# A fused transformer-style layer on eight cores: the rotary table made on chip, a re-ordered start, and early maxima by halves of the keys

## The chip, the cores and the metric

The kernel runs on the 8 cores of one Trainium2 chip, one program on every core, with no exchange between cores. The time is that of the slowest core of one launch, in microseconds (us). Each core has TensorE (PE, matrix products), VectorE (DVE), ScalarE (ACT), GpSimd (POOL) and SyncE (SP, which here only issues DMAs).

## The reference

The input x has 2048 rows of 128 values. Four residual steps follow each other:

```python
x = x + attn_a(layernorm(x))      # 16 heads of 8, rotary q and k, all 2048 keys, full softmax
x = x + ffn(layernorm(x))         # each row mixed with the row before it, sigmoid(r) * (relu(k)^2 @ Wv)
x = x + attn_b(layernorm(x))      # attention between the 16 heads of one row
x = x + ffn(layernorm(x))
# attn_a:
q, k = rope(x @ Wq + bq), rope(x @ Wk + bk)      # rope(t) = t * cos + swap(t) * sin
p = softmax(q @ k.T / sqrt(8)); out = p @ (x @ Wv + bv); out = out @ Wp + bp
```

Only the keys, the values and `attn_a` need the whole sequence. Each core owns 256 rows (its queries), and has the sequence rolled so that its own rows come first. It computes keys and values of all 2048 rows itself, and two rows ahead of its own ("halo") for the mixing with the row before.

## The kernel before, in words

**Start.** x comes in four chunks of 512 rows (`load_x`, L372), the rotary table `trig` (cosine and signed sine, 128 x 4096 float32, 2 MB) in four further DMAs behind them (L382). For each chunk DVE takes statistics (L761, L767, L774, L776), ACT the root (`deviation`, L539), POOL normalises (L427; chunk 0 is halved between DVE, L852, and ACT, L587), PE transposes (`turn_chunk`, L1130), ACT copies the result to `xnT` (`copy_turned`, L543), PE forms keys and swapped keys (`keys`, L1138 and L1139), and DVE applies the rotation (`rope_k`): two products that read PSUM and `trig` and write SBUF tiles (L785, L789), and a sum of the two (L792) into `kf`. Queries likewise (L1143, L1144, L797 to L802).

**Splitting.** Scores are formed in bfloat16 from three-part sums: `kf` is split into high, middle and low parts. ACT casts the high part (L553) and the middle part (L557), POOL subtracts (L438, L442), for the last chunk DVE does (L835, L840). The parts are stacked into rows of `kst`: for heads 0 and 1 by PE (`gather_k`, L1180, with ACT's copy `fill_k`, L577), for heads 2 to 15 by DMAs (`stack_k`, L360) which SP and POOL issue once all four chunks are split.

**Maxima.** The row maximum of each head comes first: 64 items, 4 per head (2 halves n of the keys by 2 query tiles qt), each a pair of PE matmuls (`max_scores`, L1282) into one of two pairs of PSUM banks and one DVE reduction over 1024 columns (`take_max`, L899). After 4 items `join_max` (L906) gives `nmax` of the head. An item needs the one two before it to have been taken. Items 0 and 1 (head 0, first half) run before the values are finished; `gather_k` for the second half and for head 1, and `values` 2 and 3, stand between items 1 and 2 in PE's queue, with the halo scores (L1206) and 6 idle matmuls (`busy`, L1119).

**Main loop.** `pe_order` writes out PE's order. From item LEAD = 6 on a quantum of scores follows each maximum: `fold` (L1300, L1303) puts the negated maximum into the queries, ACT copies it (L642), PE forms scores (L1318) and ACT takes the exponential (L651, 128 of them), PE multiplies with the values (L1335). The ring of 3 PSUM banks for scores needs all values copied and all four `fill_k` done. The rest, from 140 us on, is one chain through the other three steps of the reference.

**Idle matmuls** of zeros on `acc_sb` stand at the start (WARM_UP = 14), behind the halo scores, and behind items 3 to 5.

Of the kernel before, what the change touches and what calls it, by code (L numbers as in the profile page):

```python
# [13 lines left out]
F32 = mybir.dt.float32  # L14
BF16 = mybir.dt.bfloat16
# [29 lines left out]
WARM_UP, WARM_WAIT, WARM_START = 14, 5, (6, 3)  # L45
# [38 lines left out]

STACK_JOBS = ((0, 0), (1, 0), (0, 1), (1, 1))
STACK_BANKS = (6, 0, 1, 0)
V_BANKS = (2, 3, 2, 3)
# [3 lines left out]

LEAD = PER_HEAD + 2
# [12 lines left out]
def pe_order():  # L105
# [11 lines left out]
    for i in range(QUANTA + LEAD + 1):  # L117
        q = i - LEAD
        h, j = divmod(q, PER_HEAD)
        scores = [("score", h, 2 * j), ("score", h, 2 * j + 1)] if 0 <= q < QUANTA else []  # L120
        if q == 0:

            order += scores
            scores = []
        if i < MAX_ITEMS:
            order.append(("max", i))
        if j == PER_HEAD - 1 and -1 <= q < QUANTA - 1:
            order.append(("fold", h + 1))
        order += scores
# [16 lines left out]
def build(nc, x_in, xh_in, trig_in, w_early_in, w_late_in, cols_in, const_in, dmask_in, ones_in, sel_in, out):  # L146
    with ExitStack() as ctx:
# [22 lines left out]
        trig = early[:, 0:2 * S].rearrange("p (c k t) -> p c k t", c=CHUNKS, k=2)  # L170
        xn = early[:, 2 * S:3 * S].rearrange("p (n d) -> p n d", n=TILES)
# [57 lines left out]
        def in_xnT(n):  # L229
# [36 lines left out]
        trig_loaded = [sem(f"trig_loaded_{c}") for c in range(CHUNKS)]  # L266
# [17 lines left out]
        (k_high, k_rest, k_mid, k_low, q_high, q_rest, q_mid, q_low) = map(sem, (  # L284
            "k_high", "k_rest", "k_mid", "k_low", "q_high", "q_rest", "q_mid", "q_low"))
# [43 lines left out]

        def parts_of(part, c):  # L330
            return k_parts[:, part, c % HALVES, c // HALVES, :]
# [36 lines left out]
        def _(sp):  # L368
            x_rows = x_in.rearrange("(c n p) d -> c p n d", c=CHUNKS, p=P)

            def load_x(c):
                sp.dma_start(x[:, c * TPC:(c + 1) * TPC, :], x_rows[c]).then_inc(x_loaded[c], 16)  # L372

            load_x(0)
            sp.dma_start(const[:], const_in).then_inc(const_loaded, 16)
# [5 lines left out]
            for c in range(CHUNKS):  # L381
                sp.dma_start(trig[:, c], trig_in[:, c]).then_inc(trig_loaded[c], 16)  # L382

            sp.dma_start(stack_sel[:].bitcast(F32), sel_in).then_inc(sel_loaded, 16)
            for a, b in HALF_ROWS:
                sp.dma_start(kst[a:a + MPARTS, PE_STACKED:].rearrange("p n t -> p (n t)").bitcast(F32),
                             ones_in).then_inc(rows_filled, 16)

# [11 lines left out]
            sp.wait_ge(k_low, CHUNKS)  # L400
            for h in range(PE_STACKED, H):
                stack_k(sp, h, 1)
            sp.dma_start(w_late[:].rearrange("p k n -> p (k n)"), w_late_in).then_inc(late_loaded, 16)
            sp.dma_start(dmask[:].rearrange("p k n -> p (k n)"), dmask_in).then_inc(late_loaded, 16)
            sp.dma_start(xh[:], xh_in).then_inc(xh_loaded, 16)
# [7 lines left out]
        def _(pool):  # L413
# [7 lines left out]
            pool.memset(qst[:, PE_STACKED:, :].rearrange("p h t -> p (h t)").bitcast(F32), 0.0).then_inc(filled, 1)  # L421


            for c in range(1, CHUNKS):
                pool.wait_ge(shift_ready, c + 1)
                for n in range(c * TPC, (c + 1) * TPC):
# [1185 lines left out]
```

## Time and profile before

| | us |
|---|---|
| median of 3 runs | 187.31 (186.47 to 187.5) |
| the profiled execution's own time | 186.99 |
| span of its slowest core (core 0), first to last instruction | 185.2 |
| outside the span | 1.79 |
| spans of the other seven cores | 179.5 to 181.2 |

Busy time on core 0: PE 161.8 us (87%), DVE 130.9 (71%), ACT 114.9 (62%), POOL 60.8 (33%). PE's busy time counts idle matmuls as well, and matmuls at half clock. Spans of the cores and the clock that TensorE was granted are shown core by core; the page and the traces below are of core 0 where no other core is named.

### The profile page before, as it was taken

The page shows a single profiled execution, that of the slowest core. Times are in us where ns is not written, and L with a number is a line of the kernel's source. Part 1 is how long each engine was busy: PE and PEld are TensorE (multiplying, and loading weights), DVE is VectorE, ACT ScalarE, POOL GpSimd, SP SyncE. Part 2 cuts the span into 40 slices and gives each one's busy share as a digit, 9 for nine tenths or more (in the row PEclk, how much of TensorE's full clock was granted, in tenths as well). Part 3 has the DMA queues.
Part 4 walks back from the last instruction along what each step waited for, and adds up shares of the span by engine and source line. Part 5 has one row for each costly group of instructions (what it writes and reads, how often), then busy time and mean ns, then how long its engine had stood idle before and what let it go on. Part 6 is the DMA issues. An engine that isn't in the chain of part 4 may idle for free.

```text
span 185.2 us, 3609 instructions; the slowest of 8 cores (179.5 to 185.2 us)
## 1 busy us (share of the span) xinstructions
PE 161.8 (87%) x1333; PEld 74.8 (40%) x1333; DVE 130.9 (71%) x237; ACT 114.9 (62%) x240; POOL 60.8 (33%) x130
## 2 busy tenths in 40 slices
PE   7489859989868999999999999999887897987883
PEld 2146336722332333343433333333333473576542
DVE  1646999712997897989797997997302456999642
ACT  3222447314597898979889898998974754314151
POOL 8737455160444044532556544120110002110000
PEclk9957996558996999999999999999999999999999
DMA  4995003353444446202222012000000000000000
GB/s 132 224 239 199 30 16 85 96 61 50 55 69 68 60 69 210 20 5 21 25 21 21 11 14 25 2 5 0 0 4 0 0 4 0 0 0 0 4 0 28
DMA packets 6804, 8.67 MB, mean 47 GB/s; under 512 B 1934, under 2 KB 4768, under 8 KB 6784
## 3 DMA queue, kind: packets, MB, share of 16 engines
q1 hardware_dynamic: 5220, 7.07, 16.2%
q0 software_dynamic: 1568, 1.38, 6.6%
q8 instruction: 11, 0.18, 0.4%
q14 instruction: 5, 0.04, 0.1%
HBM read 5.37 MB, written 0.33 MB: 31 GB/s over the span
## 4 chain that ended last, share of the span: by engine, by line
PE 56%; DVE 17%; ACT 13%; DMA 7%; issue 5%; SPq 2%; DVEq 0%
PE psum L1335 17%; PE psum L1318 10%; PE psum L1282 9%; DMA probs<-in_trig 7%; ACT probs L651 6%; PE psum L1154 3%; PE psum L1119 3%; ACT L534 2%; DVE kf L792 2%; PE psum L1344 2%; PE psum L1300 2%; DVE probs L785 2%; DVE probs L789 1%; DVE probs L1040 1%; DVE probs L1024 1%
## 5 line engine op out<-in xcount | busy, mean ns | idle before, releaser
L899 DVE TENSOR_REDUCE mpart<-psum 128x1 f32<-128x1024 f32 x64 | 75.6, 1218 | 10.1 <-PE psum L1282 9.9
L651 ACT ACTIVATE probs<-psum 128x512 f32<-128x512 f32 x128 | 69.6, 596 | 8.0 <-PE psum L1318 5.5
L1335 PE MATMUL psum<-probs,v 128*32 128x256 f32 x512 | 40.9, 397 | 0.0
L1318 PE MATMUL psum<-qmx,kst 50*128 50x256 bf16 x256 | 25.3, 273 | 3.4 <-ACT probs L651 2.3
L1282 PE MATMUL psum<-kst,qst 50*128 50x512 bf16 x128 | 25.6, 399 | 0.3 <-ACT kst L577 0.2
L360 POOL DMA_DIRECT2D kst<-k_parts x42 | 24.4, 590 | 4.3 <-DVE k_parts L840 4.1
L459 POOL CAST nmax_p<-nmax 128x4 bf16<-128x4 f32 x16 | 3.2, 202 | 54.2 <-DVE nmax L906 54.2
L1282 PEld LDWEIGHTS psum<-kst,qst 50*128 50x128 bf16 x128 | 6.2, 93 | 24.7 <-issue 20.4
L1335 PEld LDWEIGHTS psum<-probs,v 128*32 128x32 f32 x512 | 10.9, 109 | 12.6 <-issue 11.3
L1318 PEld LDWEIGHTS psum<-qmx,kst 50*128 50x128 bf16 x256 | 9.6, 94 | 14.0 <-ACT probs L651 8.8
L1119 PE MATMUL psum<-acc_sb 128*128 128x512 bf16 x29 | 10.6, 524 | 1.2 <-DVE acc_sb L842 1.2
L534 ACT ACT_TABLE_LOAD x8 | 10.3, 1283 | 0.8 <-PEq L1606 0.7
L1402 PE MATMUL psum<-kst 114*128 114x512 bf16 x36 | 9.5, 380 | 0.2
L642 ACT CAST qmx<-psum 114x256 bf16<-114x256 f32 x16 | 6.0, 373 | 4.8 <-PE psum L1303 4.3
L761 DVE BATCH_NORM_STATS2 stats<-x 128x6 f32<-128x128 f32 x16 | 3.5, 281 | 7.4 <-DMA x<-in_x 7.4
L1505 PE MATMUL psum<-probs,const 128*128 128x128 f32 x48 | 6.4, 284 | 2.2 <-DVE probs L1046 1.7
L912 DVE RECIPROCAL o_rden<-o_sum 128x4 f32<-128x4 f32 x7 | 1.2, 177 | 8.6 <-POOL o_sum L468 8.6
L1154 PE MATMUL psum<-w_early,xnT 128*128 128x128 f32 x32 | 7.0, 398 | 0.2 <-DVE probs L789 0.2
L1505 PEld LDWEIGHTS psum<-probs,const 128*128 128x128 f32 x48 | 5.7, 191 | 3.1 <-DVE probs L1046 2.0
L1138 PE MATMUL psum<-xnT,w_early 128*128 128x512 f32 x8 | 5.3, 752 | 1.8 <-DVE probs L789 0.9
L1154 PEld LDWEIGHTS psum<-w_early,xnT 128*128 128x128 f32 x32 | 6.2, 295 | 1.6 <-issue 1.2
L427 POOL TENSOR_SCALAR probs<-x,rstd,shift 128x128 f32<-128x128 f32 x12 | 5.2, 450 | 4.8 <-DVE shift L776 4.8
(202 smaller groups left out, 211.6 us busy)
## 6 DMA issues: line engine op xcount, KB each, us to landing
probs<-in_trig SPq DMA_DIRECT2D x4, 512.0 KB, 12.4
x<-in_x SPq DMA_DIRECT2D x4, 256.0 KB, 6.0
w_late<-in_w_late SPq DMA_DIRECT2D x1, 832.0 KB, 5.5
kst<-k_parts SPq DMA_DIRECT2D x14, 48.0 KB
kst<-k_parts POOLq DMA_DIRECT2D x14, 48.0 KB, 2.6
kst<-k_parts SPq DMA_DIRECT2D x14, 32.0 KB
kst<-k_parts POOLq DMA_DIRECT2D x14, 32.0 KB, 2.7
qst<-q_scratch SPq DMA_DIRECT2D x2, 168.0 KB
```

The lines of the kernel that those rows point to most:

```text
L360: queue.dma_start(kst[a + first:a + first + n * HD, h, :], k_parts[h * HD:(h + 1) * HD, part, half].rearrange("r n t -> r (n t)").unsqueez ...
L534: act.activation(warm[:, n:n + 1], eps[:], func)
L642: act.copy(qmx[0:ALL_ROWS, h % 2, :], psum[0:ALL_ROWS, n % SLOTS, 0:OWN]).then_inc(ring_taken, 1)
L651: act.activation(probs[:, (h // 2) % 2, h % 2, KT_ITEM * g:KT_ITEM * (g + 1), :].rearrange("p t n -> p (t n)"), bank(n % SLOTS), ACT.Exp, ...
L899: dve.tensor_reduce(mpart[:, h % 2, r % QT, r // QT:r // QT + 1], max_banks(i), AX_X, ALU.max).then_inc(max_taken, 1)
L1119: pe.matmul(to, warm_rows[:, 0:to.shape[0]], warm_rows[:], start=True, stop=True)
L1154: last = pe.matmul(bank(V_BANKS[c])[:, i * P:(i + 1) * P], xnT[:, at:at + P], w_early[:, WV, :], start=True, stop=True)
L1282: last = pe.matmul(max_banks(i)[:, half * CHUNK:(half + 1) * CHUNK], qst[a:b, h, qt * P:(qt + 1) * P], kst[a:b, h, n * CHUNK:(n + 1) * CHU ...
L1318: last = pe.matmul(bank((first + half) % SLOTS)[:, k * OWN:(k + 1) * OWN], kst[a:b, h, t * P:(t + 1) * P], qmx[a:b, h % 2, :], start=True, ...
L1335: last = pe.matmul(acc_strips(pair)[STRIP * s:STRIP * (s + 1), :], v32[:, t, 2 * pair + e, :], probs[:, pair % 2, e, t, :], start=(it == 0 ...
L1402: pe.matmul(bank(7), kst[0:ALL_ROWS, 1, 0:P], kst[0:ALL_ROWS, 1, 0:CHUNK], start=True, stop=True)
L1505: last = pe.matmul(bank(4 if t == 0 else 3, 0, P), ident, prod[:, 2 + t, g * P:(g + 1) * P], start=(g == 0), stop=(g == HV_SLICES - 1))
```

## The change

What it does, part by part:

- **Table.** Instead of `trig` a table of 24 rows comes in (4 frequencies by cosine and sine, by three bfloat16 parts, 2048 columns, with two selection matrices ahead of them: 24 x 2304 bfloat16, 0.11 MB), second on SP's queue. PE makes each chunk of `trig` from it by 2 matmuls (`trig_chunk`), ACT copies 1024 columns from PSUM (`copy_trig`). Chunks 2 and 3 use banks 6 and 7, which queries and values need afterwards.
- **x** is laid out by the host so that each partition of a chunk is one line of 2 KB instead of four of 512 B. `w_late`, `dmask` and `xh` are loaded ahead of the query and key DMAs, not behind them.
- **Normalising.** Chunk 0: three tiles on DVE, one on POOL. Chunks 1 to 3: two tiles on POOL and two on ACT.
- **Rotation.** The second product writes a PSUM bank in place, and the sum reads it there. DVE splits chunk 2 where it split chunk 3, POOL chunks 0, 1 and 3.
- **PE order.** trig, turns, keys and queries interleaved; `values` 0 and 1 come between the keys, all values use bank 6, so each waits for the copy of the one before. The table load of the exponential moves from behind the last `fill_k` to the middle of the start.
- **Maxima.** Heads 0 and 1 are taken by halves: (0, n=0), (1, n=0), (0, n=1), (1, n=1). `gather_k` (1,0) and `values` 3 stand behind item 0, `gather_k` (0,1) ahead of item 4, (1,1) behind item 5; halo scores behind item 5. Two idle matmuls precede items 2 to 10. The first scores come at items 7, 8 and 9 (1, 1 and 2 quanta), from item 10 on as before.

The diff, cut:

```diff
-WARM_UP, WARM_WAIT, WARM_START = 14, 5, (6, 3)
+WARM_UP, WARM_TURN, WARM_KEYS, WARM_MAX = 9, 3, 2, 2
+TRIG_BANKS = (4, 6, 6, 6)
-STACK_BANKS = (6, 0, 1, 0)
-V_BANKS = (2, 3, 2, 3)
+STACK_BANKS = (0, 1, 0, 1)
+V_BANK = 6
+MAX_SEQ = [(h, n, qt) for n in range(2) for h in range(PE_STACKED) for qt in range(QT)]
+MAX_SEQ += [(h, n, qt) for h in range(PE_STACKED, H) for n in range(2) for qt in range(QT)]
-HALO_EARLY = {1: ("halo scores",), 2: ("halo max",), LEAD - 1: ("halo spread",)}
-HALO_AT = {1: ("halo turn",), 20: ("halo v",), 28: ("halo out",), 36: ("halo proj",)}
+FIRST_SCORES = {LEAD + 1: (0,), LEAD + 2: (1,), LEAD + 3: (2, 3)}
+HALO_EARLY = {5: ("halo scores",), 7: ("halo max",), 9: ("halo spread",)}
+HALO_AT = {4: ("halo turn",), 20: ("halo v",), 28: ("halo out",), 36: ("halo proj",)}
...
+        def rope_at(c):
+            return work[:, c % 2, :], bank(4 + c % 2)
...
# SP
             load_x(0)
+            sp.dma_start(table.bitcast(F32), table_in).then_inc(table_loaded, 16)
...
-            for c in range(CHUNKS):
-                sp.dma_start(trig[:, c], trig_in[:, c]).then_inc(trig_loaded[c], 16)
...
# ACT
+            def copy_trig(c):
+                act.wait_ge(trig_ready, c + 1)
+                act.copy(trig[:, c].rearrange("p k t -> p (k t)"),
+                         psum[:, TRIG_BANKS[c]:TRIG_BANKS[c] + 2, :].rearrange("p k t -> p (k t)")).then_inc(trig_copied, 1)
...
             deviation(0)
+            copy_trig(0)
+            copy_trig(1)
+            copy_turned(0)
             deviation(1)
+            copy_trig(2)
+            normalise(1)
             deviation(2)
+            copy_trig(3)
+            copy_turned(1)
+            normalise(2)
             deviation(3)
+            k_high_part(0)
             copy_turned(2)
+            normalise(3)
+            preload(1, ACT.Exp)
             q_high_part()
             k_mid_part(0)
+            copy_turned(3)
+            copy_v(0)
+            q_mid_part()
             k_high_part(1)
+            k_high_part(2)
             k_mid_part(1)
+            copy_v(1)
+            k_mid_part(2)
             fill_q()
             fill_k(0, 0)
             k_high_part(3)
+            copy_v(2)
+            fill_k(1, 0)
             k_mid_part(3)
             copy_v(3)
             fill_k(0, 1)
             fill_k(1, 1)
-            preload(1, ACT.Exp)
# PE
+            def trig_chunk(c):
+                if c >= 2:
+                    pe.wait_ge(trig_copied, c)
+                for k in range(2):
+                    last = pe.matmul(bank(TRIG_BANKS[c] + k), table[:, k * P:(k + 1) * P],
+                                     table[:, 2 * P + c * CHUNK:2 * P + (c + 1) * CHUNK], start=True, stop=True)
+                last.then_inc(trig_ready, 1)
...
             turn_chunk(0)
+            trig_chunk(2)
+            busy(WARM_KEYS, bank(1))
             keys(0)
+            turn_chunk(1)
+            trig_chunk(3)
             queries()
+            keys(1)
+            turn_chunk(2)
+            values(0)
+            keys(2)
+            turn_chunk(3)
+            values(1)
+            keys(3)
...
+                if 2 <= i <= PER_HEAD + LEAD:
+                    busy(WARM_MAX, max_banks(i)[:, 0:CHUNK])
...
-            values(0)
-            values(1)
+            values(2)
             for o in ORDER:
                 if o[0] == "max":
-                    if o[1] == 2:
+                    if o[1] == 4:
                         gather_k(0, 1)
+                    max_scores(o[1])
+                    if o[1] == 0:
+                        gather_k(1, 0)
+                        values(3)
+                    if o[1] == 5:
                         gather_k(1, 1)
```

## Rows read from the trace of the kernel before

**Rows 1.** The page, part 2: granted TensorE clock, tenths, in 40 slices of 4.63 us.

```profile
PEclk9957996558996999999999999999999999999999
```

**Rows 2.** The cores: span and mean granted clock.

```profile
core 0: 185.2 us, clock 0.935
...
core 6: 180.4 us, clock 0.951
```

**Rows 3.** The chain that ended last: start, length, what.

```profile
4.39 12.17 DMA probs<-in_trig
...
38.52 1.93 PE psum L1206 x8
40.45 2.67 PE psum L1119 x6
```

**Rows 4.** DVE's timeline on core 0: start, length, operation, idle before it.

```profile
13.32 0.87 DVE L761 BATCH_NORM_STATS2 stats<-x 128x6 f32<-128x128 f32 x4 [2.20 <-DMA x<-in_x]
...
16.67 0.75 DVE L785 SCALAR_TENSOR_TENSOR probs<-psum,cols,probs 128x512 f32<-128x512 f32 x1 [1.09 <-DMA probs<-in_trig]
...
29.66 0.85 DVE L792 TENSOR_TENSOR kf<-probs 128x512 f32<-128x512 f32 x1
...
34.08 1.22 DVE L899 TENSOR_REDUCE mpart<-psum 128x1 f32<-128x1024 f32 x1
...
45.28 2.35 DVE L899 TENSOR_REDUCE mpart<-psum 128x1 f32<-128x1024 f32 x2 [4.06 <-PE psum L1282]
...
57.50 0.16 DVE L906 TENSOR_REDUCE nmax<-mpart 128x2 f32<-128x4 f32 x1
```

**Rows 5.** DVE's timeline on core 1.

```profile
52.42 0.16 DVE L906 TENSOR_REDUCE nmax<-mpart 128x2 f32<-128x4 f32 x1
```

**Rows 6.** DVE's timeline on core 6.

```profile
53.27 0.16 DVE L906 TENSOR_REDUCE nmax<-mpart 128x2 f32<-128x4 f32 x1
```

**Rows 7.** ACT's timeline on core 0.

```profile
5.75 0.30 ACT L539 ACTIVATE std<-mv,eps 128x4 f32<-128x4 f32 x1 [3.53 <-DVE mv L767]
8.30 0.88 ACT L587 ACTIVATE probs<-x,shift,rstd 128x128 f32<-128x128 f32 x2 [2.24 <-DVE shift L776]
```

**Rows 8.** PE's timeline on core 0.

```profile
11.08 2.08 PE L1138 MATMUL psum<-xnT,w_early 128*128 128x512 f32 x2 [0.68 <-ACT xnT L543]
...
20.56 1.02 PE L1139 MATMUL psum<-xnT,w_early 128*128 128x512 f32 x2
...
34.07 3.78 PE L1154 MATMUL psum<-w_early,xnT 128*128 128x128 f32 x16
```

**Rows 9.** PE's timeline on core 1.

```profile
30.97 0.83 PE L1180 MATMUL psum<-k_parts,stack_sel 32*64 32x512 bf16 x6
31.73 2.05 PE L1154 MATMUL psum<-w_early,xnT 128*128 128x128 f32 x16
34.95 1.07 PE L1206 MATMUL psum<-kf,qbd 128*32 128x512 f32 x8 [1.16 <-ACT v L547]
...
39.05 0.39 PE L1282 MATMUL psum<-kst,qst 50*128 50x512 bf16 x2 [0.23 <-ACT kst L577]
```

**Rows 10.** Groups, 4 to 50 us: busy us, mean ns of one, idle before.

```profile
L442 POOL TENSOR_TENSOR k_parts<-probs,k_parts 128x512 bf16<-128x512 f32 x3 | 3.5, 1155 | 2.8 <-ACT k_parts L557 2.8
...
L577 ACT ACTIVATE kst<-psum,cols 114x512 bf16<-114x512 f32 x4 | 2.7, 684 | 5.5 <-PE psum L1180 5.5
L553 ACT CAST k_parts<-kf 128x512 bf16<-128x512 f32 x4 | 2.5, 618 | 3.5 <-DVE kf L792 3.5
...
L543 ACT COPY xnT<-psum 128x512 f32<-128x512 f32 x4 | 2.2, 588 | 3.1 <-PE psum L1130 3.1
...
L534 ACT ACT_TABLE_LOAD x1 | 1.3, 1283 | 0.0
```

**Rows 11.** Groups, 50 to 140 us.

```profile
L659 ACT COPY acc_sb<-psum 128x256 f32<-128x256 f32 x7 | 2.6, 374 | 0.3 <-PE psum L1335 0.2
```

**Rows 12.** One line: shortest, median and longest, ns.

```profile
L792 DVE TENSOR_TENSOR kf<-probs x4: 691/1118/1450, 18.1 to 29.7; 128x512 f32<-128x512 f32 x4
```

More of the change, by code:

```diff
@@ L119, in pe_order @@
         h, j = divmod(q, PER_HEAD)
[L120 to L124, printed above, removed]
         if i < MAX_ITEMS:
             order.append(("max", i))
-        if j == PER_HEAD - 1 and -1 <= q < QUANTA - 1:
-            order.append(("fold", h + 1))
-        order += scores
+        for s in FIRST_SCORES.get(i, (q,) if PER_HEAD <= q < QUANTA else ()):
+            if s == 0:
+                order.append(("fold", 0))
+            if s % PER_HEAD == PER_HEAD - 1 and s < QUANTA - 1:
+                order.append(("fold", s // PER_HEAD + 1))
+            order += [("score", s // PER_HEAD, 2 * (s % PER_HEAD) + half) for half in range(HALVES)]
         if i in HALO_EARLY:
@@ L844, in _ @@
             variances(0)
[L845 to L858 removed]
+            scales(0)
+            dve.wait_ge(shift_ready, 1)
+            for n in range(TPC - 1):
+                last = dve.tensor_scalar(xn[:, n, :], x[:, n, :], rstd[:, n:n + 1], shift[:, n:n + 1], ALU.mult, ALU.add)
+            last.then_inc(xn_ready[0], 1)
+            statistics(1)
+            variances(1)
+            statistics(2)
+            scales(1)
+            variances(2)
+            statistics(3)
+            scales(2)
+            variances(3)
             rope_k(0)
+            k_add(0)
+            scales(3)
             rope_q()
+            q_add()
             rope_k(1)
+            k_add(1)
             split_q()
[L863 removed]
+            rope_k(2)
+            k_add(2)
+            split_q_low()
             rope_k(3)
+            k_add(3)
+            k2_rest_part()
+            k2_low_part()
             dve.wait_ge(const_loaded, 16)
@@ L916, in _ @@
                 h, r = divmod(i, PER_HEAD)
-                if i == 0:
-                    last_k_rest()
-                if i == 1:
-                    last_k_low()
+                for head in range(H):
+                    if i + 1 == maxes_of(head):
+                        join_max(head)
+                if i == 6:
+                    dve.tensor_scalar(one_less[:], cols[:, MU_R:MU_K + 1], -1.0, 1.0, ALU.mult, ALU.add).then_inc(
+                        one_less_ready, 1)
                     halo_max()
-                if r == PER_HEAD - 1:
-                    join_max(h)
-                if i == PER_HEAD - 1:
+                if i == 8:
                     halo_top()
```

235 lines of the change are left out of this document (119 added, 116 removed).

## The prediction

> **What bounds the kernel now.** I read the cores first, then the chain of waits, then the start engine by engine. Core 0 has the longest span, 185.2 us against 180.4 on core 6 [rows 2]; the execution took 186.99, so 1.8 lie outside the span. The median of the runs, 187.31, is 0.3 above this execution; I make the sum against 186.99 and don't correct for it.
>
> From 58 us on the kernel is one long steady loop and a chain behind it that the diff does not touch. What it does touch ends when DVE joins the maximum of head 2 (items 0 to 11 taken): at 57.50 on core 0 [rows 4], 52.42 on core 1 [rows 5], 53.27 on core 6 [rows 6]. From there to the end core 0 needs 127.7, core 6 127.1. So the question is when this join comes.
>
> Three things make it late. (1) The first rotation starts at 16.67, released by the table's DMA, which takes 12.17 us from issue [rows 3, 4]. (2) Between item 1 (ends 35.30) and item 2 (45.28) DVE takes no maximum for 10 us, 4.06 of it idle in one piece [rows 4]: values, halo scores and idle matmuls hold PE. (3) TensorE's clock is at its lower level, 1.2 GHz, in the slice from 9.3 and in those from 32 to 42 us [rows 1]: there the same key product takes 2.08 against 1.02 [rows 8], eight value matmuls 3.78/2 = 1.89 against 2.05/2 = 1.03, the halo scores 1.93 [rows 3] against 1.07 on core 1 [rows 9].
>
> **The change, part by part.** I walk the new order at full clock (2.4 GHz) on core 0's times, then add for the clock.
>
> *Table.* 2 MB of DMA go, 0.11 MB come. PE adds 8 matmuls of 512 bfloat16 columns, which on this trace are 0.22 to 0.44 each (2.67/6 at the lower clock [rows 3], half of it at the higher), beside waits for x at first. ACT adds four copies of 1024 columns. No row shows one; 256 columns take 0.374 [rows 11], 512 take 0.588 [rows 10], so two ends: 0.6 (if length did not count) and 1.18 (two copies of 512). The slope gives 0.588 + 2 x 0.214 = 1.02; I take that, 4.1 us in all. Less DMA ought also to bring x sooner, but chunk 3 lands at 13.32 now [rows 4] and in the new order nothing needs it before 10 us and a delay of 3 us more would vanish in the 1.5 us that DVE waits below, plus ACT's own queue. I cost it at nothing, up to 1 if x is as late as now.
>
> *ACT's queue sets the pace of the new start.* Root of chunk 0 ends 6.05 [rows 7]; table copies 0 and 1 to 8.1, turned 0 to 8.7. PE: two key products (1.02 each) to 11.1, transposes and table 3 (about 1.1) to 12.25. ACT's copy of table 3 ends 13.35; only then may the queries go (1.1), keys 1 (2.05) to 16.5, turn 2 to 17.15. ACT: turned 2 to 17.8, half of the normalising (0.88 [rows 7]) to 18.7, the table load with its first use (1.28 [rows 10] + 0.2) to 20.2, query cast 0.4, middle cast 0.62 to 21.2, turned 3 to 21.8, copy of values 0 to 22.4. All values share one bank, so values 1 waits for that copy, and keys 3 stand behind it: 23.5, then 25.5. DVE: two products (0.75) and the sum (0.69) to 27.8. Before it was 30.51 [rows 4]: 2.7 gained out of a first rotation that starts about 4 us earlier (12.0, now paced by DVE's statistics). DVE's waits between, about 1.5 for the query cast, cost nothing since keys 3 are later.
>
> *The sum that reads PSUM.* It took 0.69 alone and up to 1.45 [rows 12]; the long ones are those beside POOL's subtraction (1.155 [rows 10]). I take 0.69 for all four; its ends are 0.69 and 1.45, and the 0.76 would matter for chunk 3 alone. The Trainium skill (SBUF — State Buffer, "SBUF: two separate sides") has a DVE operation with two SBUF inputs and a GpSimd operation that reads SBUF exclude each other for the whole instruction; by that rule the new sum, with one input in PSUM, is free of it, but the two subtractions of chunk 2 that move to DVE are not, and would each take up to 1.45. The trace agrees as to the sums; for these two, by my schedule, POOL is idle then (its subtraction for chunk 1 ends at 26.6), so 0.69.
>
> *To item 0.* DVE's first subtraction for chunk 2 ends 28.5, ACT's middle cast 29.2, and behind it in ACT's queue stand the fills of q (0.59) and of k for head 0 (0.68) to 30.5. DVE itself finishes chunk 2 and the halo query at 31.4; item 0 ends 32.7 (33.6 before). The k stacks of heads 2 to 15 start when chunk 3 is split, 34.5 (35.9 before), and head 2 is needed at 45: no wait. w_late on SP is now ahead of them and of the query DMAs, issued about 7 us, and away long before 24.
>
> *Items 1 to 11.* Item 1 needs all values copied: values 2 copied 31.8, gather and values 3 on PE (0.83, 1.03 [rows 9]) to 33.0, copied 33.7; item 1 ends 35.5. Items 2 and 3 need nothing more: 36.7, 37.9. Each has two idle matmuls (0.43) and 0.39 of its own on PE, less than DVE's 1.22 [rows 4], so they are hidden at full clock. Item 4: gather (0.83), fill (0.68), matmuls: ends 39.6, item 5 40.9. Item 6: a gather, halo scores 1.07 and 0.8: 42.0, ends 43.3. The halo maximum and a small operation (0.85) are now in DVE's queue here, item 7 ends 45.3. Items 8 to 11 with the halo row (0.35): the join of head 2 stands at 51.0. That is 6.5 before core 0's, 1.4 before core 1's, and the 10 us hole is closed. The first exponential comes about 44, so the loop follows the maxima as before (from item 10 on with the same lead).
>
> *Clock.* PE is sparse from 25.5 to 36 in the new order too: gathers with 32 rows, waits for ACT. Such a stretch came before the fall on core 0. I expect a stretch at 1.2 GHz in the slowest core. If it ends at 36, values 3 and the gather cost 0.86 + 0.83 and item 1 0.3, in all about 2.3; if it ends at 42, item 2 to 4 (idle pair and matmuls 1.5 instead of 0.8, so PE passes DVE's 1.22) and a second gather bring it to 3.7. I take 3.0.
>
> *Sum:* 51.0 + 3.0 + 127.1 (core 6's remainder; core 0's is 127.7) + 1.8 = 182.9.
>
> **The rivals.**
> - *The clock holds* at 2.4 GHz through the maxima, for the idle matmuls ahead of items 2 to 10 and the denser keys: 51.0 + 127.1 + 1.8 = 179.9. For it: core 1 shows the full rate at 31 to 39 [rows 9]. Against: no idle matmuls from 10 to 36 us, and eight cores to go wrong.
> - *ACT isn't the pace*: copies shorter (0.6 each would give 1.7) or values 1 not waiting; keys 3 about 2.1 earlier: 180.8. Against: 23 us of ACT work are written out in one order.
> - *The clock stays low through all maxima* to 50 us: every gather 0.83, values 3 and halo scores 0.86 dearer, items paced by PE at 1.5: +7.5, so 187.4, no change.
> - *Lower clock from the keys on*: the idle matmuls at the start are now 9 + 3 + 2, spread over waits, and if PE runs at 1.2 GHz from 9 us (as now [rows 1]) the first keys cost 2.1 more and the turn and table behind them 0.9; with the low maxima 190.4. It is the slower case; it decides once both stretches together cost more than 8.3 (188.2 - 179.9). For it: the clock is low at exactly that place now, after a wait of PE; against: PE's wait there, for the statistics of chunk 1, goes.
> - *The 2 MB were hidden anyway*: if only the maxima's order gained, the join would come some 1.5 later than I say, 184.4; inside my forecast's own range.
>
> **How the numbers follow.** Forecast 0.55 (its own range 181.2 to 185.0), clock holds 0.15, ACT not the pace 0.10, low through the maxima 0.12, low from the keys 0.08. Faster and slower are counted from 0.5% of 187.31, which is what such a measurement can tell: below 186.4, above 188.2. Faster: 0.55 + 0.15 + 0.10 and a sixth of the 0.12, 0.82; same 0.10; slower 0.08. The range that leaves out no more than 2 in 10: 179.5 (the lower part of "clock holds" falls out, 0.06) to 187.4 (half of the fourth case and the fifth, 0.14).
>
> **What would show it.** In the changed kernel: the first rotation at about 12 us, with no wait for a DMA; table copies of 1.0 on ACT; the last key sum at 27.8 with PE's wait for the copy of values 0 ahead of keys 3; sums of 0.69 only; item 1 at 35.5 and from there no hole in DVE over 1.5 us at full clock; the join of head 2 at 51 to 55; behind it 127 as before. I am wrong if the join of head 2 is later than 57 on the slowest core, if the remainder grows by more than 1 (a loop that runs with less lead), or if the last key sum is later than 30 at full clock.

## The result: slower, 194.27 us, and the profile after

The changed kernel takes 194.27 us in the median of 4 runs (192.87 to 195.77), the kernel before beside it 187.41 (186.47 to 188.51). The ratio is 1.0336, 95% interval 1.022 to 1.0453. Forecast were 182.9 and "faster". The profiled execution is the longest of the four, 195.77, of which 1.9 lie outside the span. Executions in which one die lags behind the other, or that take over 1.5% more than the shortest, count in the medians but not in the ratios, and the profiled one is of that kind. The low clock told below is not its alone: the cores of the other three were granted 0.902 to 0.943 in the mean, those of the kernel before 0.935 to 0.962.

The page's clock in 40 slices, now of 4.85 us, with the group of the maxima (busy us, mean ns | idle before, released by; first that of the kernel before), and the cores:

```profile
PEclk9999999555588569999999999999999999999999
...
L899 DVE TENSOR_REDUCE mpart<-psum 128x1 f32<-128x1024 f32 x64 | 75.6, 1218 | 10.1 <-PE psum L1282 9.9
...
L951 DVE TENSOR_REDUCE mpart<-psum 128x1 f32<-128x1024 f32 x64 | 76.3, 1219 | 21.8 <-PE psum L1358 21.5
...
core 0: 192.4 us, clock 0.894
...
core 4: 184.2 us, clock 0.954
...
core 7: 193.9 us, clock 0.921
```

Against [rows 1] the clock is low from 34 to 53 us in one piece, and again from 63 to 73. The spans of the kernel before were 179.5 to 185.2 us; now the best core, the one with the least time at 1.2 GHz, ends at 184.2. DVE is idle for 21.8 us ahead of its maxima, 21.5 of it for their matmuls, where it was 10.1.

DVE on core 7 (start, length, operation, idle before it), which answers to [rows 4]:

```profile
15.76 0.75 DVE L828 SCALAR_TENSOR_TENSOR probs<-psum,cols,probs 128x512 f32<-128x512 f32 x1 [1.71 <-PE psum L1205]
...
27.29 1.41 DVE L868 TENSOR_TENSOR q_parts<-probs,q_parts 128x256 bf16<-128x256 f32 x1
...
30.78 0.69 DVE L836 TENSOR_TENSOR kf<-probs,psum 128x512 f32<-128x512 f32 x1
...
34.59 1.22 DVE L951 TENSOR_REDUCE mpart<-psum 128x1 f32<-128x1024 f32 x1 [0.46 <-PE psum L1358]
39.30 1.23 DVE L951 TENSOR_REDUCE mpart<-psum 128x1 f32<-128x1024 f32 x1 [3.49 <-PE psum L1358]
40.81 1.22 DVE L951 TENSOR_REDUCE mpart<-psum 128x1 f32<-128x1024 f32 x1 [0.28 <-PE psum L1358]
...
46.16 1.23 DVE L951 TENSOR_REDUCE mpart<-psum 128x1 f32<-128x1024 f32 x1 [2.62 <-PE psum L1358]
...
52.45 1.22 DVE L951 TENSOR_REDUCE mpart<-psum 128x1 f32<-128x1024 f32 x1 [3.37 <-PE psum L1358]
...
64.81 0.16 DVE L958 TENSOR_REDUCE nmax<-mpart 128x2 f32<-128x4 f32 x1
```

The first rotation waits for no DMA, but for PE. The 10 us hole is closed, and three waits of 2.6 to 3.5 us stand in its place; between them an item comes every 1.5 us, where DVE could take one every 1.22. The join of head 2 is at 64.81; from there to the end 129.1.

PE on core 7 at the same places, which answers to [rows 8, 9]:

```profile
12.10 1.91 PE L1204 MATMUL psum<-xnT,w_early 128*128 128x512 f32 x2
13.80 1.91 PE L1205 MATMUL psum<-xnT,w_early 128*128 128x512 f32 x2
...
35.90 2.08 PE L1221 MATMUL psum<-w_early,xnT 128*128 128x128 f32 x8
38.65 0.61 PE L1358 MATMUL psum<-kst,qst 50*128 50x512 bf16 x2 [0.68 <-ACT v L570]
39.19 1.03 PE L1171 MATMUL psum<-acc_sb 128*128 128x512 bf16 x2
40.16 0.60 PE L1358 MATMUL psum<-kst,qst 50*128 50x512 bf16 x2
...
42.20 1.49 PE L1247 MATMUL psum<-k_parts,stack_sel 32*64 32x512 bf16 x6
...
48.96 1.94 PE L1279 MATMUL psum<-kf,qbd 128*32 128x512 f32 x8
```

These are the long forms: 1.91 where [rows 8] have 1.02, 1.49 for [rows 9]'s 0.83, 2.08 for eight values, 1.94 for 1.07. The pair of idle matmuls (1.03) and the item's own (0.60) follow each other every 1.50 us: the idle ones pace the maxima. One caution in reading: in 10 to 15 us this core's granted clock reads 1.00 beside products of 1.91 us, so the length of a known instruction is the surer sign.

### The profile page after: what moved, and what is told of

It reads as the page before. It is cut to its first block, busy times and chain, and to the rows that moved or that the text cites. A ratio compares the mean times of both kernels' runs of the same rounds, so it can differ in the third digit from the quotient of the medians.

```text
span 193.9 us, 3639 instructions; the slowest of 8 cores (184.2 to 193.9 us)
## 1 busy us (share of the span) xinstructions
PE 171.8 (89%) x1344; PEld 74.0 (38%) x1344; DVE 129.0 (67%) x238; ACT 119.4 (62%) x248; POOL 58.9 (30%) x125
## 4 chain that ended last, share of the span: by engine, by line
PE 67%; ACT 15%; DVE 12%; issue 4%; DVEq 0%
PE psum L1411 16%; PE psum L1358 11%; PE psum L1394 10%; PE psum L1171 7%; ACT probs L692 5%; ACT L557 3%; PE psum L1247 2%; PE psum L1376 2%; PE psum L1177 2%; PE psum L1205 2%; PE psum L1204 2%; PE psum L1420 2%; PE psum L1221 2%; PE psum L1194 1%; DVE probs L1092 1%
## 5 line engine op out<-in xcount | busy, mean ns | idle before, releaser
L951 DVE TENSOR_REDUCE mpart<-psum 128x1 f32<-128x1024 f32 x64 | 76.3, 1219 | 21.8 <-PE psum L1358 21.5
L692 ACT ACTIVATE probs<-psum 128x512 f32<-128x512 f32 x128 | 69.6, 596 | 10.5 <-PE psum L1394 8.3
L1411 PE MATMUL psum<-probs,v 128*32 128x256 f32 x512 | 41.8, 405 | 0.0
L1358 PE MATMUL psum<-kst,qst 50*128 50x512 bf16 x128 | 27.6, 427 | 2.3 <-ACT kst L603 1.7
L1394 PE MATMUL psum<-qmx,kst 50*128 50x256 bf16 x256 | 26.0, 279 | 2.9 <-ACT probs L692 1.2
L1171 PE MATMUL psum<-acc_sb 128*128 128x512 bf16 x32 | 14.5, 579 | 2.1 <-DVE acc_sb L885 1.2
L603 ACT ACTIVATE kst<-psum,cols 114x512 bf16<-114x512 f32 x4 | 2.8, 688 | 11.0 <-PE psum L1247 11.0
L1221 PE MATMUL psum<-w_early,xnT 128*128 128x128 f32 x32 | 5.4, 323 | 1.6 <-ACT v L570 1.6
L1171 PEld LDWEIGHTS psum<-acc_sb 128*128 128x128 bf16 x32 | 2.8, 117 | 10.4 <-issue 7.1
L611 ACT COPY probs<-psum 128x1024 f32<-128x1024 f32 x4 | 4.0, 1014 | 4.4 <-PE psum L1177 4.4
```

The source lines that it names most:

```text
L692: act.activation(probs[:, (h // 2) % 2, h % 2, KT_ITEM * g:KT_ITEM * (g + 1), :].rearrange("p t n -> p (t n)"), bank(n % SLOTS), ACT.Exp, ...
L951: dve.tensor_reduce(mpart[:, h % 2, qt, n:n + 1], max_banks(i), AX_X, ALU.max).then_inc(max_taken, 1)
L1171: pe.matmul(to, warm_rows[:, 0:to.shape[0]], warm_rows[:], start=True, stop=True)
L1221: last = pe.matmul(bank(V_BANK)[:, i * P:(i + 1) * P], xnT[:, at:at + P], w_early[:, WV, :], start=True, stop=True)
L1358: last = pe.matmul(max_banks(i)[:, half * CHUNK:(half + 1) * CHUNK], qst[a:b, h, qt * P:(qt + 1) * P], kst[a:b, h, n * CHUNK:(n + 1) * CHU ...
L1394: last = pe.matmul(bank((first + half) % SLOTS)[:, k * OWN:(k + 1) * OWN], kst[a:b, h, t * P:(t + 1) * P], qmx[a:b, h % 2, :], start=True, ...
```

## The experiments

All runs are compared by the same three points of each trace, over the eight cores: start of the last key sum, first exponential, and from there to the end of the span. From the join of head 3 to the end every core of every kernel takes 120.7 to 121.9 us, so but for this 1.2 us the difference arises before it. "Before" is the median of the kernel before in the same session. The ratio of the changed kernel is taken against times of 186.47 to 188.51 us of the kernel before, those of e1 to e12 against 182.86 to 186.74. That favours the changed kernel, so its 1.034 can't be set against the other ratios, that of e4 for one; between rows the medians serve better.

| | median us | before | ratio to before, 95% | spans | last key sum | first exp. | exp. to end |
|---|---|---|---|---|---|---|---|
| before | 187.41 | | | 179.5-185.2 | 28.1-30.0 | 44.6-50.4 | 133.4-136.4 |
| after | 194.27 | 187.41 | 1.034 (1.022-1.045) | 184.2-193.9 | 26.4-30.8 | 49.5-55.3 | 134.7-138.6 |
| e1 no idle pairs | 190.30 | 187.13 | 1.025 (1.017-1.032) | 181.1-189.3 | 26.2-30.3 | 44.2-50.0 | 136.9-139.5 |
| e2 idle in the waits | 184.25 | 186.64 | 1.001 (0.995-1.006) | 177.3-182.3 | 26.0-30.1 | 41.8-45.9 | 134.7-138.7 |
| e3 new start, old maxima | 189.27 | 186.64 | 1.025 (1.016-1.035) | 180.5-185.5 | 26.5-30.4 | 46.3-51.9 | 133.5-135.3 |
| e4 longer idle run | 190.65 | 186.64 | 1.034 (1.028-1.040) | 185.6-188.1 | 26.3-28.5 | 49.6-52.6 | 134.7-138.5 |
| e5 before, with halves | 185.59 | 186.64 | 1.005 (1.000-1.010) | 178.8-182.4 | 26.7-30.2 | 44.1-46.8 | 134.7-136.8 |
| e6 = e2 + e4 | 182.85 | 187.13 | 0.987 (0.981-0.993) | 176.4-180.6 | 25.8-28.7 | 41.6-44.5 | 134.7-136.1 |
| e7 = e6, table load back | 181.53 | 187.13 | 0.979 (0.973-0.985) | 176.5-178.8 | 25.8-28.3 | 41.6-44.1 | 134.7-136.0 |
| e8 = e6, halo chain early | 181.92 | 187.13 | 0.976 (0.968-0.984) | 176.6-177.6 | 26.3-27.2 | 42.4-43.3 | 134.2-134.3 |
| e11 = e7 + e8 | 181.06 | 186.51 | 0.981 (0.972-0.989) | 176.9-178.3 | 25.9-28.0 | 42.0-44.1 | 134.2-135.4 |
| e9 = e11, values later | 181.16 | 186.51 | 0.980 (0.973-0.987) | 175.5-178.0 | 24.2-26.7 | 41.3-43.8 | 134.2-135.3 |
| e12 = e9, free first turn | 182.05 | 186.51 | 0.986 (0.976-0.996) | 175.7-180.1 | 24.1-28.1 | 41.2-45.2 | 134.2-135.3 |
| e10 before, more idle | 184.60 | 186.51 | 0.993 (0.987-0.999) | 178.1-183.8 | 27.0-29.4 | 43.9-50.3 | 133.5-137.3 |

### e2: idle matmuls inside PE's waits

The pairs ahead of items 2 to 6 go (10 idle matmuls), and 21 come ahead of the waits of items 0 to 6, so this kernel has 29 around the maxima where the changed one has 18.

```diff
+            WARM_WAITS = {0: (6, bank(1)), 1: (3, bank(0)), 2: (2, bank(0)), 3: (2, bank(0)), 4: (4, bank(1)),
+                          5: (2, bank(1)), 6: (2, bank(0))}
             def max_scores(i):
+                if i in WARM_WAITS:
+                    busy(*WARM_WAITS[i])
...
-                if 2 <= i <= PER_HEAD + LEAD:
+                if 7 <= i <= PER_HEAD + LEAD:
```

> The changed kernel, with the idle matmuls moved: 6 ahead of item 0 and 3 ahead of item 1, where PE stands waiting for ScalarE, and those of items 2 to 6 (2, 2, 4, 2, 2) placed ahead of the item's waits and not behind them; items 7 to 10 keep their 2. Theory 'clock': what costs the time is that PE runs at 1.2 GHz from about 32 to 50 us on every core while DVE waits 21 us for maxima; with PE kept busy through its waits the clock stays or comes back before 40 us, the join of head 2 comes at 52 to 58 instead of 58 to 65, and the time is 184 to 190. Rival 'order': the order by halves is slow at any clock, since a gather, a fill and the halo scores now stand between maxima; then the clock may rise but the time stays within 1.5 of 194. Rival 'start': the start is what lost; same, 194.

Core 0, the one core of this kernel at full clock from its first keys on until 140 us; first PE, then DVE:

```profile
9.14 1.02 PE L1204 MATMUL psum<-xnT,w_early 128*128 128x512 f32 x2
...
27.35 1.46 PE L1171 MATMUL psum<-acc_sb 128*128 128x512 bf16 x6
...
32.44 0.60 PE L1171 MATMUL psum<-acc_sb 128*128 128x512 bf16 x2
32.97 0.39 PE L1363 MATMUL psum<-kst,qst 50*128 50x512 bf16 x2
...
26.02 0.69 DVE L836 TENSOR_TENSOR kf<-probs,psum 128x512 f32<-128x512 f32 x1
...
32.55 3.49 DVE L951 TENSOR_REDUCE mpart<-psum 128x1 f32<-128x1024 f32 x3 [1.71 <-PE psum L1363]
...
49.37 1.23 DVE L951 TENSOR_REDUCE mpart<-psum 128x1 f32<-128x1024 f32 x1 [0.82 <-PE psum L1363]
50.62 0.16 DVE L958 TENSOR_REDUCE nmax<-mpart 128x2 f32<-128x4 f32 x1
```

Three maxima follow each other without a gap, and the join of head 2 comes at 50.62 against 64.81. All eight cores were granted 1.00 from 25 to 45 us. Windows of both kernels beside each other (busy time of PE, PEld, DVE, ACT, POOL with counts; then the clock, DMA share, GB/s), first core 7 of the changed kernel:

```profile
40.00:45.00 5.00, 4.13 (x15) 0.83 (x14) 2.98 (x3) 0.69 (x1) 2.79 (x5) 0.50 0.54 60
...
60.00:65.00 5.00, 4.30 (x28) 1.56 (x28) 2.61 (x3) 4.30 (x10) 0.00 (x0) 0.63 0.34 50
65.00:70.00 5.00, 5.00 (x35) 1.32 (x35) 2.45 (x2) 2.60 (x6) 2.12 (x5) 0.50 0.41 67
```

and core 0 of this one:

```profile
40.00:45.00 5.00, 4.42 (x31) 1.43 (x29) 4.96 (x8) 3.04 (x7) 2.97 (x8) 1.00 0.55 59
...
60.00:65.00 5.00, 4.72 (x55) 1.80 (x55) 4.06 (x5) 4.18 (x10) 2.13 (x5) 1.00 0.48 67
```

PE's busy share is much the same; it gets twice as many instructions done (x31 for x15, idle ones among them), and DVE takes 8 for 3. The clock in the maxima is the largest part of the loss: by idle matmuls alone the median falls by 10 us, from 194.27 to 184.25, the near end of the 184 to 190 that the theory gave; the order of the maxima stayed, so the rival "order" falls. How much is the place of the idle matmuls and how much their number no run separates. What is left shows in the other cores: six of them still run the first keys below full clock, and their last key sum is at 27.8 to 30.1.

### e1 and e4: each half alone

e1 drops the pairs:

```diff
-WARM_UP, WARM_TURN, WARM_KEYS, WARM_MAX = 9, 3, 2, 2
+WARM_UP, WARM_TURN, WARM_KEYS, WARM_MAX = 9, 3, 2, 0
```

> The changed kernel without the two idle matmuls ahead of items 2 to 10. At 1.2 GHz a pair (1.03 us) and the item's own two matmuls (0.5 of PE's time) make 1.50 us per item against DVE's 1.22. Theory 'pairs are on the path, too few to lift the clock': without them items 2, 3, 5, 7 come 0.3 to 1.0 sooner while the clock is low, but it comes back later still; 191 to 196, near the 194 of the changed kernel. Rival 'pairs keep the clock from being worse': clearly slower, over 197. Rival 'pairs are the loss': 188 or less.

Core 0 of this kernel, PE; and a window:

```profile
38.22 1.04 PE L1358 MATMUL psum<-kst,qst 50*128 50x512 bf16 x4 [0.68 <-ACT v L570]
40.15 0.61 PE L1358 MATMUL psum<-kst,qst 50*128 50x512 bf16 x2 [0.90 <-DVE mpart L951]
...
60.00:65.00 5.00, 5.00 (x37) 1.34 (x35) 2.65 (x4) 2.87 (x6) 2.13 (x5) 0.50 0.36 61
```

Without the pairs PE waits for DVE again, items come 1.2 apart at 1.2 GHz too, and the median is 4 us lower than the changed kernel's: the five executions take 189.95 to 191.21, those of the changed kernel, in another session, 192.87 to 195.77. That is just below the 191 to 196 of my theory, and above the 188 of "pairs are the loss". But the clock now stays at 0.50 until 65 us on six cores, and from the first exponential on these need 139.2 to 139.5. So the pairs cost about 0.3 us an item while the clock is low, and give an earlier end of the low stretch; placed ahead of the items they cost more than they give.

e4 lengthens the idle run ahead of the first turn:

```diff
-WARM_UP, WARM_TURN, WARM_KEYS, WARM_MAX = 9, 3, 2, 2
+WARM_UP, WARM_TURN, WARM_KEYS, WARM_MAX = 9, 10, 2, 2
```

> The changed kernel with 10 idle matmuls instead of 3 ahead of the first turn (PE waits there 1 to 3 us for the early weights). Theory 'clock': on six of eight cores the first keys run at 1.2 GHz and the last key sum comes 3 to 4 us later than on core 4; with PE busy up to the turn all cores do as core 4, which takes 3 to 4 us off the slowest core: 190 to 191. Rival 'order' and rival 'start' (weights and ScalarE's queue set the pace, not PE's clock): no change within 1, 194.

Every core has its first keys at full clock, the latest last key sum is at 28.5 (30.8 in the changed kernel), the median 3.6 us lower, as the theory had it; the maxima remain at 0.50. There are two separate stretches, then. Both edits together make e6:

> Both edits on PE's idle matmuls at once: the changed kernel with them inside the waits of items 0 to 6, and 10 instead of 3 ahead of the first turn. The two stretches at 1.2 GHz are separate in the traces so far (first keys: last key sum at 26 against 30 us; maxima: 7 to 10 us). Theory 'clock': the two add up; all cores then look like core 0 of the run with idle matmuls in the waits (177.3 us span, clock full from 5 us), spans 177 to 180, time 179.5 to 182. Rival: the second edit is hidden by the queues once the maxima run at full clock; then as that run, 184.

It takes 182.85 us, less than before by 1.3% (0.7 to 1.9), but more than the 179.5 to 182 of the theory: cores 0, 4 and 7 start the first turn only at 10.5 to 10.8 us, behind the longer idle run, and on five cores the clock dips at 45 to 55. That it is the forecast's 182.9 is chance: the forecast held 3.0 us for a low clock in the maxima, which this kernel doesn't have, and nothing for a late first turn.

### e3, e5 and e10: which part is worth what

e3 keeps the new start, and has the order of maxima, halo and idle matmuls (6 and 3) of the kernel before. One thing stays as changed: `gather_k` (1,0) and `values` 3 stand behind item 0, where the kernel before has them behind item 1.

```diff
-MAX_SEQ = [(h, n, qt) for n in range(2) for h in range(PE_STACKED) for qt in range(QT)]
-MAX_SEQ += [(h, n, qt) for h in range(PE_STACKED, H) for n in range(2) for qt in range(QT)]
+MAX_SEQ = [(h, n, qt) for h in range(H) for n in range(2) for qt in range(QT)]
...
+HALO_EARLY = {1: ("halo scores",), 2: ("halo max",), LEAD - 1: ("halo spread",)}
+WARM_START = (6, 3)
```

> The changed kernel's start (table on chip, PSUM sums, values between keys) with the order of the maxima, of the gathers, of the halo and of the idle matmuls (6 and 3) as before the change. Theory 'clock': the old order has a run of idle matmuls and both gathers in one piece; the clock is back by 42 us and the time is near that of before, 186 to 189 (start a little earlier on cores whose clock held at the first keys). Rival 'order': the same direction, 186 or less, with DVE's hole back in place. Rival 'start': the new start is the loss, and this stays at 191 or more.

e5 is the other half: the kernel before with maxima by halves, the first scores and idle pairs as changed, the start as it was (2 MB table, sums in SBUF).

```diff
+MAX_SEQ = [(h, n, qt) for n in range(2) for h in range(PE_STACKED) for qt in range(QT)]
...
+                    if o[1] == 1:
+                        gather_k(1, 0)
+                        values(2)
+                        values(3)
```

> The kernel before with only the second half of the change: maxima of heads 0 and 1 by halves, gathers, halo scores and first scores placed as in the change, two idle matmuls ahead of items 2 to 10, start untouched. Theory 'clock': it loses as well, since the idle run of 6 and 3 is gone and PE stays at 1.2 GHz: 189 to 194. Rival 'order': 191 to 195 too, but with a loss also on cores whose clock is full. Rival 'start': this part alone gains by closing DVE's hole: 182 to 186.

e3, the new start without the new order, is slower (1.025; its 189.27 us lie between my theory's 189 and the 191 of the rival "start"): its last key sum is not sooner on the slowest core (30.4 against 30.0), and item 1 ends at 39 to 40 on six cores, where it was 33.8 to 36.3. Part of that is the place of the gather and the values behind item 0: from item 0 to item 1 it is 1.74 us in the kernel before, 2.94 in e2 at full clock, and 4.7 on these six cores at 1.2 GHz.

e5, the new order with the old start, is not slower by more than 1% (1.005), and its median of 185.59 is in the 182 to 186 of the rival "start"; my theory had 189 to 194, and fell. Without the idle run of 6 and 3 the clock came back all the same: the low stretch comes at 25 to 35 and the clock is back at 1.00 by 40 us on all cores; in the kernel before it is back by 35 on seven cores, on core 0 after 40. In the changed kernel and in e3 it begins only at about 30. Core 0 of e5, then core 5 of e3:

```profile
30.00:35.00 5.00, 5.00 (x23) 2.88 (x23) 4.93 (x8) 2.77 (x6) 1.39 (x2) 0.50 0.46 124
...
40.00:45.00 5.00, 5.00 (x30) 1.17 (x30) 3.13 (x4) 2.17 (x3) 1.40 (x4) 1.00 0.38 55
...
35.00:40.00 5.00, 4.32 (x22) 2.08 (x18) 1.51 (x2) 1.78 (x3) 2.49 (x4) 0.50 0.32 94
40.00:45.00 5.00, 4.77 (x24) 1.41 (x20) 0.80 (x2) 0.90 (x2) 2.39 (x5) 0.69 0.54 60
```

So the low stretch falls onto the maxima where the new start is in; which part of the start moves it there, or keeps it there longer, no run shows.

e10 asks what idle matmuls alone do for the kernel before: 10 more at the start, 2 and 3 ahead of the first two gathers, 5 ahead of the halo scores.

```diff
-WARM_UP, WARM_WAIT, WARM_START = 14, 5, (6, 3)
+WARM_UP, WARM_WAIT, WARM_START = 24, 5, (6, 3)
...
             def gather_q():
+                busy(2, bank(STACK_BANKS[0]))
...
             def gather_k(h, n):
                 i = STACK_JOBS.index((h, n))
+                if i == 0:
+                    busy(3, bank(STACK_BANKS[0]))
...
                 if o[0] == "halo scores":
+                    pe.wait_ge(max_taken, 1)
+                    busy(5, max_banks(0)[:, 0:CHUNK])
                     halo_scores()
```

> The kernel before, with 10 idle matmuls more at the start, 2 and 3 ahead of the first two gathers, and 5 ahead of the halo's scores: nothing but idle matmuls, so that its clock is up where that of the kernel before was down (first keys at 1.2 GHz, 1.9 to 2.1 us in place of 1.02; the values ahead of item 0, 3.38 us in place of 2.3). Theory (the new order is worth something at equal clock): first exponential about 2 us sooner than in the kernel before (44 to 45 in place of 46 to 47), from there to the end 133.5 to 134 as before, median 184.5, so that the new order with the same care for the clock (182.85) is still 1.5 or more faster. Rival (the whole of the gain is idle matmuls): median 182.9 or less.

The theory held: 184.60, first exponential at 43.9 to 44.7 on seven cores, 133.5 to 134.3 from there where the clock holds. Three cores dip at 45 to 60, one from 25 to 50. The best versions beat the kernel before by 2%, idle matmuls alone by 0.7% (0.1 to 1.3). The rest, 3.5 us between the medians of e10 and e11 in one session, is the change together with e7 and e8 and with idle matmuls that were tried several times there and once here; for the change alone the nearest pair is e10 and e6, 1.75 us between medians, with intervals that overlap.

### e7, e8, e11, e9, e12: what is left in the new order

e7 puts the table load back behind the last fill, on top of e6.

```diff
             normalise(3)
-            preload(1, ACT.Exp)
             q_high_part()
...
             fill_k(1, 1)
+            preload(1, ACT.Exp)
```

> The kernel with both idle edits, and ScalarE's table load for the exponential moved from the middle of the start back behind the last fill. Theory 'ScalarE's queue paces the start': the load (1.28 and 0.2) stands ahead of the query cast, turned 3 and the copy of values 0, for which PE and keys 3 wait 1.65; without it the last key sum comes about 1.4 sooner and the time falls by 1.0 to 1.5 against the run with both idle edits. Rival: PE's own queue (keys 2, turn 3) sets it, or the load comes back ahead of the first scores; within 0.5.

The median falls by 1.3 us, which is within the theory's 1.0 to 1.5, but not by its way. Measured from the start of the first turn the last key sum comes 17.4 us later in e7, 17.9 in e6: 0.5 of the 1.4. Besides, the clock dips on one core where it dipped on five, and so five cores need 134.7 to 134.9 from the first exponential on, where one did. What the load's 1.4 us had hidden is another wait; PE, then DVE of core 2:

```profile
21.42 1.16 PE L1221 MATMUL psum<-w_early,xnT 128*128 128x128 f32 x8 [1.16 <-ACT v L570]
22.41 1.02 PE L1204 MATMUL psum<-xnT,w_early 128*128 128x512 f32 x2
...
24.34 0.75 DVE L828 SCALAR_TENSOR_TENSOR probs<-psum,cols,probs 128x512 f32<-128x512 f32 x1 [2.00 <-PE psum L1205]
```

Values 1 wait 1.16 us for the copy of values 0, and the last keys wait behind both. e9 changes this, on top of e7 and e8.

```diff
             turn_chunk(3)
-            values(1)
             keys(3)
+            values(1)
```

> The long-idle kernel with the table load behind the fills and the halo chain earlier, and besides the values of chunk 1 behind the keys of chunk 3 on TensorE. In the trace of the kernel with the table load moved (core 2) TensorE waits 1.16 us with the values of chunk 1 for ScalarE's copy of chunk 0's values, then takes 1.0 us for them, and only then comes to the last keys, whose operand was ready 1.5 us before they began; VectorE stands idle for 2.00 us ahead of the last rotation. Theory (values between the projections hold back the last keys): last key sum 1.5 us after its place in the kernel without this edit (measured from the first turn: 15.2 us in place of 16.7), item 0 and the first exponential as much sooner, median about 179.4. Rival (item 0 is set by the gathers and the values block behind them): last key sum sooner, item 0 not, median as in the kernel without this edit, about 181.0.

The last key sum is 1.4 sooner (16.0 behind the first turn), the median the same as e11's (181.16 and 181.06), as the rival had it. Core 1:

```profile
29.45 1.46 PE L1172 MATMUL psum<-acc_sb 128*128 128x512 bf16 x6
30.84 0.39 PE L1364 MATMUL psum<-kst,qst 50*128 50x512 bf16 x2
```

The fill that item 0 needs is done at 29.92 (ACT takes 0.69 for it from 29.23 on), and the six idle matmuls end at 30.9: what had been a wait is now idle work on the path. From the first turn to the first exponential 33.0 are left of e11's 33.5. Half a microsecond arrives, under what the comparison can tell.

e8 moves the halo's maximum and spread ahead of the first scores, on top of e6; in DVE's queue `halo_max` goes behind item 5, `halo_top` behind 6, the small operation behind 9.

```diff
-HALO_EARLY = {5: ("halo scores",), 7: ("halo max",), 9: ("halo spread",)}
+HALO_EARLY = {5: ("halo scores",), 6: ("halo max",), 7: ("halo spread",)}
```

> The kernel with both idle edits, and the halo maximum, its row and its exponential two items earlier (halo max behind item 6, spread behind item 7, DVE's parts behind items 5 and 6, the small operation behind item 9). It tests why the join of head 2 comes 7.8 us after that of head 1 at full clock, where the prediction had 5.6 and the kernel before 4.7: items 10 and 11 stand in PE's queue behind the halo spread and scores that wait for ScalarE. Theory 'queue behind the halo chain': the interval falls to 6.5 or less and the time by about 1 against the run with both idle edits. Rival: only ScalarE's exponentials pace it, the halo's 1.06 us of ScalarE is spent either way; interval and time within 0.5.

The interval from the join of head 1 to that of head 2 did not move (7.75 us on core 2; 7.79 in e6), so my theory of it fell. PE, then ACT of core 2:

```profile
47.54 0.40 PE L1400 MATMUL psum<-qmx,kst 50*128 50x256 bf16 x4 [0.85 <-ACT probs L692]
...
45.17 2.23 ACT L692 ACTIVATE probs<-psum 128x512 f32<-128x512 f32 x4
47.28 0.38 ACT L683 CAST qmx<-psum 114x256 bf16<-114x256 f32 x1
47.95 2.20 ACT L692 ACTIVATE probs<-psum 128x512 f32<-128x512 f32 x4 [0.29 <-PE psum L1400]
```

Scores stand ahead of items 10 and 11 in PE's queue and wait for a bank that an exponential frees; ACT has 0.29 us of idle time in 5. In this stretch ACT sets the pace. The join of head 2 is no measure of the end, either: from it to the join of head 3 it is 5.0 to 9.1 us over all cores and kernels, and only from there on the time is the same. The gain of e8 is elsewhere: every core takes 134.2 or 134.3 from there, where e6 has 134.7 to 136.1 with dips of the clock at 45 to 55 on five cores.

> The two last edits together, table load behind the fills and halo chain earlier. Theory (they act at different places): last key sum 16.7 us after the first turn in place of 17.2, and 134.2 us from the first exponential to the end, median about 181.0. Rival (either alone did all there was by keeping the clock up): 181.5 to 181.9.

Together they take 181.06, the theory's number, but that is not distinguishable from either alone. e12 lets the first turn go without the early weights:

```diff
-WARM_UP, WARM_TURN, WARM_KEYS, WARM_MAX = 9, 10, 2, 2
+WARM_UP, WARM_TURN, WARM_KEYS, WARM_MAX = 9, 6, 6, 2
...
             pe.wait_ge(const_loaded, 16)
-            pe.wait_ge(early_loaded, 16)
...
             busy(WARM_KEYS, bank(1))
+            pe.wait_ge(early_loaded, 16)
             keys(0)
```

> As the kernel with the values behind the last keys, with the first turn no longer waiting for the early weights (the first keys wait for them), and the idle matmuls there split 6 ahead of the turn and 6 behind it. Theory (the first turn stands behind the weights' transfer, 8.4 to 9.8, and behind the idle matmuls where they run at 1.2 GHz, up to 10.9): turn at 7.3 to 8.5, first keys at 9.2 to 10, so 0.5 us off the slowest cores, median about 178.9. Rival (shorter idle run ahead of the keys leaves cores at 1.2 GHz for the first keys): 1.9 us each on some cores, last key sum up to 3 us later there, median 181 to 182.

It fell: the turn starts at 7.2 to 7.6 on five cores, yet the last key sum on the best core is where e9 has it (24.1 against 24.2). Behind the turn the first keys have the table's matmuls and six idle ones (1.47 us) ahead of them and start at 9.6 to 9.7 on four cores, where e9's earliest are at 9.75; core 3 alone waits for the weights there, 0.30. Its clock drops to 0.66 at 15 to 20 us and it ends last, at 180.1. The median, 182.05, is at the upper end of the rival's 181 to 182.

## Why the prediction was wrong

The median is 11.4 us above the forecast, the profiled execution 12.9. Against core 0 of e2, which ran my walk at full clock, core 7's account of the latter is:

- *Last key sum* 30.78 against 26.02: 4.8. The turn starts 1.8 later (9.29, 7.48). That is not the clock's: PE stands idle for 0.88 us ahead of it, where the other cores wait for the early weights, so at full clock it would start no sooner. The other 3.0 are: two key products cost 0.89 more each, turn, table and idle pair about 1.2. These 3.0 are my rival "lower clock from the keys", chance 0.08; the changed kernel has it on seven of eight cores (first product 1.91 or 1.92).
- *From there to the join of head 2* 34.0 against 24.6: 9.4. I had priced a stretch through all maxima at 7.5 and given it 0.12.
- *The remainder* 129.1 against 127.1 on core 6: 2.0, for the clock falls again at 60 to 70. I had no term for this.
- My walk was 0.4 too long (51.0, measured 50.62), and outside the span lie 0.1 more. 4.8 + 9.4 + 2.0 - 0.4 + 0.1 - 3.0 = 12.9.

**The step that failed is the clock term**: +3.0 for one stretch, measured 14.4 in three (3.0, 9.4 and 2.0). The wait for the early weights, 1.8, I had at nothing. (The lower end of the +3.0, "about 2.3", adds up to 2.0 by its own terms; that changes nothing.) I let the low stretch end at 36 to 42 because the kernel before came back there, and called the idle pairs "hidden at full clock" where the question was the other clock: at 1.2 GHz they are the longest thing in an item, and although I wrote down their 1.5 against 1.22, I charged it to three items. The condition for the slower case, both stretches costing more than 8.3 together, was met with 12.4. Of my three signs of being wrong two came: the join of head 2 stands at 64.81, later than 57, and the remainder grew by 2.0, more than 1.

The Trainium skill (TensorE: Matmul & The Clock Gate, "Terms") takes as the penalty the throttled time times one minus the ratio, which with the two levels here is span x (1 - mean clock). The estimate by it is 193.9 x 0.079 = 15.3 for core 7, 184.2 x 0.046 = 8.5 for core 4 and 20.4 for core 0. Over e2's 177.3, less the later first turn (1.8, 1.1 and 1.0), 14.8, 5.8 and 14.1 are measured: it is near on core 7 and too high by 2.7 and 6.3 on the others. For core 0 of the kernel before it gives 12.0 [rows 2], so those rows held a warning.

**Step by step, at full clock (e2, core 0).** First rotation 12.07 (said 12.0). Table copies 1.01 (1.02). Sums that read PSUM 0.69 in every row, right, and so are the two subtractions of chunk 2, at 0.69. In e12 the last sum lies wholly beside a subtraction of POOL and takes 0.69 there too. Another instruction was lengthened: the query's last subtraction, two SBUF inputs, took 1.40 from 22.54 on beside POOL's subtraction (22.50 to 23.66), and 0.42 on core 2 of e7, where it is over as POOL's starts. That is what the Trainium skill (SBUF — State Buffer, "SBUF: two separate sides") has for two such instructions. The last key sum ended at 26.7 (27.8); what held keys 3 was the copy of values 0, as I said, with the table load ahead of it worth 0.5. Item 0 30.8 (32.7), item 1 33.7 (35.5), item 5 38.7 (40.9), item 7 42.8 (45.3): 2 us early throughout. Items 8 to 11 took 7.8 us, not 5.7, for ACT's exponentials pace them; the two misses cancel in the join, which was right (50.62, said 51.0) by luck. A "no wait for a DMA" ahead of the rotation held, but the first turn waited 1.1 to 3.1 us for the early weights on seven cores, which I had missed. "The loop follows the maxima as before" holds from the join of head 3 on, 120.7 to 121.9 us on every core, as it was before the change; from the join of head 2, where my walk ended, to that of head 3 it took 5.2 to 8.4 in the changed kernel, 5.7 to 7.9 before.

**The rivals.** "The clock holds", 179.9: core 0 of e2 would make 177.3 + 1.8 = 179.1. "ACT isn't the pace" falls, the copies are what I took. "2 MB hidden anyway" holds for cores with slow first keys only: e5 has the old table and its first exponentials at 44.1 to 46.8, e2 at 41.8 to 45.9, so the new start with e2's idle matmuls is worth some 2 us at its best and 1 at its worst. Whether fewer bytes had a part in the clock's course was not tried.

## What to carry to other kernels

Price every instruction of a start at both clocks, idle matmuls too, and sum per core: a slowest-of-eight time takes the worst, so a clock gamble that one core wins is a loss. Put idle matmuls into waits that exist at either clock, and look again after each edit, for when a wait goes they are on the path. Choose as the end of the walk a point from which every core takes the same time (here the join of head 3), not one behind which the clock can still fall.

## What the runs showed of the hardware

- The clock fell in a stretch of short matmuls on few rows with waits (25 to 35 us), and on the cores of the changed kernel stayed at 1.2 GHz for 17 us (core 4), some 20 (six cores) and 34 (core 0), although on core 7 PE then was busy 4.13 of 5.00 us; in e2 idle matmuls in those waits kept it at 2.4. I had expected it back within some 10 us.
- A longer idle run has a price too: ten of these matmuls took 2.33 us on core 2 of e7 and 3.80 on core 4, where by their length they ran in part at 1.2 GHz and held the first turn to 10.59 (8.39 on core 2).
- The granted clock in the records can read 1.00 over products of 1.91 us (core 7, 10 to 15 us).
